# Look-up by folds, bits and predicated copies, and an identity matmul ahead of each pair's scores

### What is the reference?

```python
def _L1_attn_ref(x, Wqkv, Wo):          # 16 heads of 16
    ...
    scores = jnp.einsum('bhqd,bhkd->bhqk', q, k) / math.sqrt(D)
    scores = jnp.where(causal, scores, -jnp.inf)
    attn = jax.nn.softmax(scores, axis=-1)
    ...
def _L3_attn_ref(hidden_states, wq, wk, wv, wo):   # 32 heads of 8, no mask
    ...
def _L3_ffn_ref(x, lut, gate_idx, up_idx, down_idx):
    def _ghost_linear(x, idx, lut):
        w = lut[idx]                      # 16 values, idx 256 x 688
        return jnp.einsum('bsh,oh->bso', x, w)
    gate = _ghost_linear(x, gate_idx, lut)
    up = _ghost_linear(x, up_idx, lut)
    h = jax.nn.silu(gate) * up
    return _ghost_linear(h, down_idx, lut)
```

### What was edited?

The look-up of a chunk is made anew. ScalarE folds the index three times (absolute value of index minus a constant), GpSimd compares the index and the folded values with thresholds and so obtains four bits, ScalarE writes eight leaves (two table values each, chosen by the low bit as a linear function of it), and VectorE merges them with seven copies predicated on the other bits. There is one index buffer in place of two, and LUT_DONE ends the look-up in s3 in place of s6. The host orders the table by the folds' bits and pads indices with 0, and the down projection leaves out the padded rows. The weight ring of s0 has three buffers in place of four. In s2 and s6, ahead of the scores of each pair, TensorE multiplies the bf16 identity by itself, four times side by side (512 columns), into the first bank of the pair's buffer; the scores then start that bank anew.

```diff
-    RING = 4
+    RING = 3
...
+    CHUNK, LEAVES, MERGES, LAG = 384, 8, 7, 2
+    FOLDS = (-7.5, -4.0, -2.0)
+    THRESHOLDS = (8.0, 4.0, 2.0, 1.0)
+    MERGES_AFTER = {1: (0,), 3: (1, 2), 5: (3,), 7: (4, 5, 6)}
+    @staticmethod
+    def order():
+        entries = []
+        for leaf in range(16):
+            bits = [leaf >> k & 1 for k in range(4)]
+            value = bits[0] + 0.5
+            for fold, bit in zip((2.0, 4.0, 7.5), bits[1:]):
+                value = fold + value if bit else fold - value
+            entries.append(int(value))
+        return entries
...
+        self.count = 8 * (len(chunks) + 1) + 4
...
+    def due(self, slot, slots):
+        return [divmod(self.at + n, 8) for n in share(slot, early(slots), self.until - self.at)] if slot < early(slots) else []
+    def leaf(self, c, v):
+        return (self.x0[c % 2], self.y[0], self.xa, self.y[1], self.xb, self.y[0], self.xa, self.y[1])[v]
+    def fold(self, act, c, k):
+        if k == 0:
+            if c == 0:
+                act.wait_ge(self.set_up, 4)
+            act.wait_ge(self.loaded, 16 * (c + 1))
+        else:
+            act.wait_ge(self.fold_ready, 3 * c + k)
+        if c > 0:
+            act.wait_ge(self.compared, 4 * (c - 1) + k + 2)
+        of = self.index if k == 0 else self.folded[k - 1]
+        self.nc.scalar.activation(self.folded[k], of, ACT.Abs, bias=self.fold_bias[:, k:k + 1]).then_inc(self.fold_ready, 1)
...
+    def write_leaf(self, act, c, v):
+        if v == 0:
+            act.wait_ge(self.compared, 4 * (c + 1))
+            if c >= 2:
+                act.wait_ge(self.stored[c % 2], 16 * (c // 2))
+        free = {1: 7 * (c - 1) + 4, 2: 7 * (c - 1) + 6, 3: 7 * (c - 1) + 5, 4: 7 * c, 5: 7 * c + 1, 6: 7 * c + 3, 7: 7 * c + 2}.get(v, 0)
+        if free > 0:
+            act.wait_ge(self.merged, free)
+        self.nc.scalar.activation(self.leaf(c, v), self.low_bit[:, c % 2], ACT.Identity, scale=self.steps[:, v:v + 1],
+                                  bias=self.lut[:, 2 * v:2 * v + 1]).then_inc(self.leaf_ready, 1)
...
+    def scalar(self, act, slot, slots):
+        for c, v in self.due(slot, slots):
+            if 0 <= c - 1 < len(self.chunks):
+                self.write_leaf(act, c - 1, v)
+            if c < len(self.chunks) and v in (0, 2, 4):
+                self.fold(act, c, v // 2)
+    def merge(self, dve, c, k):
+        x0, y = self.x0[c % 2], self.y
+        to, of, bit = ((x0, y[0], 1), (self.xa, y[1], 1), (x0, self.xa, 2), (self.xb, y[0], 1), (self.xa, y[1], 1),
+                       (self.xb, self.xa, 2), (x0, self.xb, 3))[k]
+        if k in (2, 5, 6):
+            dve.wait_ge(self.merged, 7 * c + k)
+        else:
+            dve.wait_ge(self.leaf_ready, 8 * c + {0: 2, 1: 4, 3: 6, 4: 8}[k])
+        if k == 0:
+            dve.wait_ge(self.compared, 4 * (c + 1))
+        dve.copy_predicated(to, self.bit[:, c % 2, 3 - bit], of).then_inc(self.merged, 1)
+    def vector(self, dve, slot, slots):
+        for c, v in self.due(slot, slots):
+            c, v = divmod(8 * c + v - self.LAG, 8)
+            if 0 <= c - 1 < len(self.chunks):
+                for k in self.MERGES_AFTER.get(v, ()):
+                    self.merge(dve, c - 1, k)
...
+    def compare(self, pool, c, k):
+        if k == 0:
+            pool.wait_ge(self.loaded, 16 * (c + 1))
+            if c >= 2:
+                pool.wait_ge(self.merged, 7 * (c - 1))
+        else:
+            pool.wait_ge(self.fold_ready, 3 * c + k)
+        if k == 3 and c >= 2:
+            pool.wait_ge(self.leaf_ready, 8 * (c - 1))
+        of = self.index if k == 0 else self.folded[k - 1]
+        to = self.low_bit[:, c % 2] if k == 3 else self.bit[:, c % 2, k]
+        pool.tensor_scalar(to, of, self.THRESHOLDS[k], None, ALU.is_ge).then_inc(self.compared, 1)
...
-    def vector(self, dve, slot, slots):
-        for n in share(slot, early(slots), self.until - self.at) if slot < early(slots) else ():
-            c, v = divmod(self.at + n, self.lut_size)
-            sums = c * (self.lut_size - 1) + v
-            if v == 0:
-
-                dve.wait_ge(self.loaded[c % 2], 16 * (c // 2 + 1))
-
-                if c >= 2:
-                    dve.wait_ge(self.stored[c % 2], 16 * (c // 2))
-
-            elif sums > self.RING:
-                dve.wait_ge(self.added, sums - self.RING)
-            term = self.term[:, (sums - 1) % self.RING] if v else self.total[:, c % 2]
-            dve.tensor_scalar(term, self.index[:, c % 2], float(v), self.lut[:, v:v + 1], ALU.is_equal,
-                              ALU.mult).then_inc(self.made, 1)
+            if c > 0:
+                pool.wait_ge(self.fold_ready, 3 * (c - 1) + 1)
+                pool.wait_ge(self.compared, 4 * (c - 1) + 1)
+            pool.dma_start(self.index, self.chunks[c][0]).then_inc(self.loaded, 16)
     def gpsimd(self, pool, slot, slots):
-        for n in share(slot, early(slots), self.until - self.at) if slot < early(slots) else ():
-            c, v = divmod(self.at + n, self.lut_size)
-            sums = c * (self.lut_size - 1) + v
+        for c, v in self.due(slot, slots):
             if c == 0 and v == 0:
                 self.load(pool, 0)
-                self.load(pool, 1)
-            if v == 0:
-                continue
-
-            pool.wait_ge(self.made, self.at + n + 1)
-
-            if v > 1:
-                pool.wait_ge(self.added, sums - 1)
-            total = self.total[:, c % 2]
-            pool.tensor_tensor(total, total, self.term[:, (sums - 1) % self.RING], ALU.add).then_inc(self.added, 1)
-            if v == self.lut_size - 1:
-
-                self.load(pool, c + 2)
-
-                pool.wait_ge(self.added, sums)
-                pool.dma_start(self.chunks[c][1], total).then_inc(self.stored[c % 2], 16)
+                pairs = self.lut.rearrange("p (v two) -> p v two", two=2)
+                pool.tensor_tensor(self.steps[:], pairs[:, :, 1], pairs[:, :, 0], ALU.subtract).then_inc(self.set_up, 1)
+                for k, fold in enumerate(self.FOLDS):
+                    pool.memset(self.fold_bias[:, k:k + 1], fold).then_inc(self.set_up, 1)
+            if c < len(self.chunks) and v in (0, 1, 3, 5):
+                self.compare(pool, c, (0, 1, 3, 5).index(v))
+            if c < len(self.chunks) and v == 6:
+                self.load(pool, c + 1)
+            if v == 3 and 0 <= c - 2 < len(self.chunks):
+                pool.wait_ge(self.merged, 7 * (c - 1))
+                pool.dma_start(self.chunks[c - 2][1], self.x0[c % 2]).then_inc(self.stored[c % 2], 16)
...
+                rows = slice(0, min(P, hidden - m * P))
                 for t in range(TILES):
                     for wp, hp in products:
-                        last = pe.matmul(pD[par][:, t], h[:, hp, m, t * P:(t + 1) * P], w["down"][:, wp, m],
+                        last = pe.matmul(pD[par][:, t], h[rows, hp, m, t * P:(t + 1) * P], w["down"][rows, wp, m],
                                          start=m == 0 and t == 0 and (wp, hp) == products[0],
                                          stop=m == M - 1 and (wp, hp) == products[-1], skip_group_check=True)
...
                     pe.wait_ge(turned_parts, 2 * NT)
                 if p >= 2:
                     pe.wait_ge(max_ready, p - 1)
+                pe.matmul(pS[p % 2][:, 0], consts["ident_bf16"], consts["ident_bf16"].unsqueeze(1).to_broadcast([P, 4, P]), start=True,
+                          stop=True, skip_group_check=True)
                 for t, (at, start, end) in enumerate(spans):
...
             def split_hi(eng, slot, count):
+                slots.of_full_bodies(beside.scalar)(eng, slot, count)
                 for i in split_at(slot):
                     split.round_hi(eng, i)
...
-LUT_DONE = {"s0": 0.3, "fold": 0.3, "s1": 0.38, "s2": 0.62, "s3": 2 / 3, "s5": 0.75, "s6": 1.0}
+LUT_DONE = {"s0": 0.62, "fold": 0.62, "s1": 0.78, "s2": 0.86, "s3": 1.0, "s5": 1.0, "s6": 1.0}
...
-            split = SplitWeights(nc, mem, "split", split_pieces, [(bias[n][:], arrays[f"a0_{n}_bias"]) for n in bias], ring=4)
+            split = SplitWeights(nc, mem, "split", split_pieces, [(bias[n][:], arrays[f"a0_{n}_bias"]) for n in bias], ring=3)
...
-                                     lut.buffers[:, 6:8].bitcast(BF16), mem)
+                                     lut.buffers[:, 6:8].bitcast(BF16), mem, after=lambda sp: lut.wait_stored(sp, len(lut.chunks)))
...
-    a["f3_lut"] = on_every_partition(i["L3_ffn_lut"])
+    a["f3_lut"] = on_every_partition(i["L3_ffn_lut"][LookedUpWeights.order()])
```

More of the change, by code:

```diff
@@ L26 @@
 I32 = mybir.dt.int32
+U8 = mybir.dt.uint8
 ACT = mybir.ActivationFunctionType
@@ L271, with __init__ @@
     RING = 2
-    def __init__(self, m, name, matrices, raw, below):
-        self.matrices, self.raw, self.below = matrices, raw, below
+    def __init__(self, m, name, matrices, raw, below, after=None):
+        self.matrices, self.raw, self.below, self.after = matrices, raw, below, after
```

(61 more changed lines are left out.)

### What did one profiled run look like?

One profiled execution on the slowest core, in us unless ns is written; L12 is line 12 of the kernel. 1 busy time (PEld: TensorE's weight loads), 2 busy tenths in 40 slices (PEclk: granted clock), 3 DMA queues, 4 the chain that ended last, 5 costly groups with the idle time before them and its releaser, 6 DMA issues. The chain is left out here.

```text
span 696.8 us, 9972 instructions; the slowest of 8 cores (687.9 to 696.8 us)
## 1 busy us (share of the span) xinstructions
PE 529.9 (76%) x3578; PEld 438.2 (63%) x3578; DVE 476.8 (68%) x885; ACT 225.6 (32%) x401; POOL 284.0 (41%) x287
## 2 busy tenths in 40 slices
PE   2489999993689687679577697964766689998485
PEld 2489999993278675345466576753665455554485
DVE  1587888964756759968546589996685976753244
ACT  1443333330343235324243310000331545545231
POOL 0026555630614447757112373630463555541001
PEclk9999999998689986956888879987786655558898
DMA  8980121200011011120020200100101010000100
GB/s 173 218 282 2 59 95 46 69 1 1 0 33 54 1 61 54 32 81 25 1 66 16 69 0 24 45 24 2 38 23 47 1 46 24 12 1 12 45 1 32
DMA packets 13921, 31.61 MB, mean 45 GB/s; under 512 B 2736, under 2 KB 5936, under 8 KB 13488
## 3 DMA queue, kind: packets, MB, share of 16 engines
q1 hardware_dynamic: 12336, 26.25, 13.7%
q0 software_dynamic: 1536, 4.72, 1.9%
HBM read 28.08 MB, written 2.88 MB: 44 GB/s over the span
## 5 line engine op out<-in xcount | busy, mean ns | idle before, releaser
L373 POOL TENSOR_TENSOR all_lut_buffers<-all_lut_buffers 128x384 f32<-128x384 f32 x180 | 188.6, 1048 | 204.8 <-DVE all_lut_buffers L355 194.1
L355 DVE TENSOR_SCALAR all_lut_buffers<-all_lut_buffers,all_lut 128x384 f32<-128x384 int32 x192 | 96.4, 533 | 0.0
L553 PE MATMUL s_pH<-s_xT,all_of_ffn 128*128 128x256 f32 x368 | 58.3, 313 | 11.6 <-DVE s_xT L638 11.6
L553 PEld LDWEIGHTS s_pH<-s_xT,all_of_ffn 128*128 128x128 f32 x368 | 54.2, 220 | 13.4 <-DVE s_xT L638 13.4
L472 POOL TENSOR_TENSOR s_rstd<-s_mean_var,all_eps 128x2 f32<-128x2 f32 x16 | 3.4, 210 | 130.8 <-DVE s_mean_var L463 130.8
L1192 ACT ACTIVATE s_probs<-s_pST 128x1024 f32<-128x1024 f32 (+1 forms) x48 | 45.8, 954 | 33.1 <-PE s_pST L1088 17.2
L1269 DVE TENSOR_REDUCE s_q_pad<-s_pS 128x4 f32<-128x1024 f32 x32 | 39.1, 1221 | 19.0 <-PE s_pS L1069 18.8
L1069 PE MATMUL s_pS<-s_kT,s_qT 24*128 24x256 f32 (+1 forms) x192 | 33.9, 460 | 7.8 <-DVE s_q_pad L1269 5.7
L1970 PE MATMUL s_pQ<-s_xT,a_q 128*128 128x256 f32 x192 | 33.4, 317 | 8.4 <-DVE s_qT L2161 5.0
L1069 PEld LDWEIGHTS s_pS<-s_kT,s_qT 24*128 24x128 f32 (+1 forms) x192 | 21.2, 281 | 27.5 <-issue 17.3
L1109 PE MATMUL s_pV<-s_probs,s_v 128*32 128x256 f32 (+1 forms) x384 | 37.2, 527 | 1.4 <-ACT s_probs L1192 1.4
(11 more groups left out here) (229 smaller groups left out, 1201.5 us busy)
## 6 DMA issues: line engine op xcount, KB each, us to landing
a_split_raw<-in_a_q SPq DMA_DIRECT2D x4, 512.0 KB, 11.5
a_split_raw<-in_a_out SPq DMA_DIRECT2D x4, 512.0 KB, 7.0
all_shared<-in_f_act SPq DMA_DIRECT2D x1, 1024.0 KB, 9.8
all_shared<-in_f_mul SPq DMA_DIRECT2D x1, 1024.0 KB, 11.8
all_shared<-in_f_down SPq DMA_DIRECT2D x1, 1024.0 KB, 13.7
a_split_raw<-in_f_act SPq DMA_DIRECT2D x2, 512.0 KB, 6.1
a_split_raw<-in_f_mul SPq DMA_DIRECT2D x2, 512.0 KB, 8.5
a_split_raw<-in_f_down SPq DMA_DIRECT2D x2, 512.0 KB, 3.5
```

The costliest lines, as they stand in the source:

```text
L355: dve.tensor_scalar(term, self.index[:, c % 2], float(v), self.lut[:, v:v + 1], ALU.is_equal, ALU.mult).then_inc(self.made, 1)
L373: pool.tensor_tensor(total, total, self.term[:, (sums - 1) % self.RING], ALU.add).then_inc(self.added, 1)
L553: last = pe.matmul(bank[:, side], weights[:, wp, c, m * P:(m + 1) * P], xT[:, par, xp, c], start=side == 0 and c == 0 and (wp, xp) == prod ...
```

### What were the times without the change?

| | us |
|---|---|
| median of three runs (range) | 699.41 (696.04 to 702.74) |
| the profiled execution's own time, and its span | 698.55, 696.8 |
| PE, PEld busy in the span | 529.9, 438.2 |
| DVE, ACT, POOL busy | 476.8, 225.6, 284.0 |
| look-up: 192 DVE products, 180 POOL additions, busy | 96.4, 188.6 |
| busy in 0 to 160 us: PE, DVE, ACT, POOL | 133.53, 114.32, 54.26, 65.11 |

### What was predicted before the run?

The prediction took TensorE at half clock to bind the later attention stage, and VectorE part of the earlier one. From 699 us it took 10 (earlier stage), 22 (clock) and 2 (between), added 5 (first stages): 670 us, between 644 and 706.

### Faster or slower?

Change in run time: +1.7%.

The changed kernel takes 710.33 us (median of four runs, 707.95 to 713.02) against 701.08 for the kernel before in the same comparison: a ratio of 1.0168, interval 1.0119 to 1.0217. (Ratios here are taken between executions in the chip's usual, faster state alone, so they are not the quotients of the medians.) It is slower by about 12 us, although VectorE and GpSimd have far less to do: VectorE's busy time fell from 476.8 to 424.5 us and GpSimd's from 284.0 to 153.1, while ScalarE's rose from 225.6 to 298.2.

The account below looks back on a forecast made before the run.

Parts of the forecast that it names:

- The step that failed: the clock: Later (grouped) attention stage: identity matmul lifts the clock for a good part; 22 us gained after its own cost.
- a risen clock would have paid: Head pairs: some 85 of 95 us TensorE-bound at half clock; all at full clock would save 42 us.
- The prediction's strongest way to the other side: Whole kernel: clock stays at 0.50, matmuls and ScalarE's work cost time, about 711 us; slower by over 1% had chance 0.16.
- the 14 us: Grouped attention, if the clock stays at 0.50: 32 matmuls of up to 0.45 us stretch the TensorE-bound loop by 14 us.
- 10 us lost in the first stages: First stages, in the case that gave about 711 us: ScalarE's new work delays them by 10 us.
- 10 to 12 of relief: Whole kernel, in the case that gave about 711 us: relief of 10 to 12 us set against the losses.
- 5 us lost over the first four stages: First four stages: TensorE waits for ScalarE's casts behind new small operations; 5 us lost, shorter weight ring included.
- the ring: First-stage weight ring, three buffers in place of four: a loss counted within the 5 us, without its own figure.
- 0.48 was estimated: ScalarE look-up: 132 new small operations of about 0.48 us each, some 63 us, most in the first stage.
- its few products: Feed-forward between the two attention stages: loses its few one-hot products on VectorE, 2 us gained.
- given 10 us: Causal attention: 44 products give way to about seven predicated copies; 10 of 27 us counted, VectorE binding only partly.

### Why was the prediction wrong?

**The main cause.** The change is slower by 12 us because the identity matmul in front of each pair's scores adds 14 us to the grouped attention, and because the first stage loses 16.5 us. Without the identity matmuls the changed kernel took 700.5 us, no different from the kernel before (ratio 1.0002), and with them alone the kernel before took 715.0 (ratio 1.0217). In the first stage, about 6 us come from a ring of three weight buffers (the kernel before with that alone: 166.0 us in place of 160.2) and about 10 from the look-up's merges on VectorE (with merges of 16 columns the changed kernel's 176.7 us fell to 166.6). Three stages win 18 us, most of it 9.5 in the feed-forward ahead of the grouped attention and 6.6 in the causal attention, the grouped attention gets 3.5 from the products that leave it, and the other three lose 7. (These are medians by stage, which sum to 16 us.)

**The step that failed: the clock.** The prediction let the identity matmul lift the clock of the grouped attention for a good part of it, and counted 22 us gained; the stage lost 10.5. The granted clock there was 0.50, the 1.2 GHz level, from 560 to 610 us on all cores before the change, on seven of eight after it and with the matmuls alone, and on five of eight without them. The matmul then costs its whole length at that level: 14.0 us over 32 pairs is 0.44 us each, and eight pairs within a stretch at 0.50 took 27.43 us with it and 24.01 without, 0.43 us each (513 cycles of 1.2 GHz for 512 columns). The trace lists 0.60 us for one; the ends of matmuls are modelled there, and the stage's time decides. That a risen clock would have paid was right: on the one core where it was at 1.00 for 41.1 us of this stage in place of 20.5, with the matmuls alone, the stage took 132.3 us in place of 141.7. The Trainium skill, in "TensorE: Matmul & The Clock Gate", Part 1, says that the gate sets its ratio by how busy the array has been recently. The trace does not show it in that plain form: TensorE was busy for 10.00 of 10 us from 570 to 580 on core 7 of the changed kernel and the clock stayed at 0.50, so a full busy time in the profile is no sign that the clock will rise.

**What was at hand for the other answer.** The prediction's strongest way to the other side gave 711 us, and the time was 710.3. It rested on the causal attention, where mask matmuls of the same kind, with twice the columns per pair, ran while the clock was at 0.50 at 310 us before. For the grouped attention it had the clock and the 14 us right, and was weighed too low. That its total is right too is in part luck: it counted 10 us lost in the first stages and 10 to 12 of relief, and the runs showed 23.6 us lost in the four stages that lost time otherwise and 21.8 of relief, so two errors of 10 to 14 us cancel.

**The same matmul did raise the clock in the causal attention.** With the identity matmuls alone, that stage was at 1.00 for 69.5 us in place of 49.1, and its mean granted clock went from 0.73 to 0.83, with masks of twice the columns there all along. So the row at 310 us does not show that such matmuls do nothing; it happened to point the right way for the other stage. The causal attention took as long as before (105.9 us, where it was 106.4), with the matmuls' own length and VectorE's work in it. Why the clock rose in one stage and not in the other was not tried and stays open.

**Relief where TensorE binds.** The products left the grouped attention, 23.1 us of VectorE and 46.8 us of GpSimd, and the stage went from 127.5 to 124.0 us without the identity matmuls: 3.5 us. TensorE had been 93% busy there from 600 to 610 us and in the changed kernel was 100% busy. In a stretch at 0.50 eight pairs took 24.34 us in the kernel before, with the products, and 24.01 in the changed kernel without the identity matmuls. VectorE's wait for scores went from 19.0 to 42.8 us in the changed kernel, which is where its freed time ended.

**The first stages: the right worry, mostly the wrong engine and a quarter of the size.** The prediction counted 5 us lost over the first four stages, the ring included, and put it down to ScalarE's new work ahead of TensorE's casts. The first stage alone lost 16.5 and the next 4.4; of the two behind, the causal attention's gain was counted apart, and the other gained 2.2: 18.7 us lost where 5 were counted. ScalarE's new operations were not small either, 0.70 us for a leaf and 0.60 for a fold where 0.48 was estimated. Yet they turned out to matter less than VectorE's. With the leaves cut to 16 columns, ScalarE's leaf time from 60 to 140 us went from 30.1 to 16.5 us and the stage gained 3.7; with the leaves written where nothing makes them wait, it gained 2.8; with only the merges cut to 16 columns, 25.2 us of VectorE down to 9.1, and ScalarE left with all its work, it gained 10.1. These gains overlap and do not add. The reason is visible in TensorE's own waits in the changed kernel from 60 to 140 us:

```profile
PE s_pOut L2154 <- DVE s_oT L2230: 3.6, 3, 1.4
PE s_pST L2113 <- DVE s_max_row L2238: 2.9, 3, 1.2
PE s_pV L2127 <- ACT s_probs L2208: 1.2, 1, 1.2
PE s_pS L2097 <- DVE s_neg_max L2270: 0.4, 1, 0.4
```

Of 8.1 us, 6.9 name VectorE; before the change all of TensorE's waits in that stretch were 1.9 us. VectorE was busy for 69.0 of 80 us there before the change and for 68.9 after it, with less of the attention done. A merge took 0.66 us there where a product took 0.44, and the merges come in runs of two and three, so maxima and remainders of the attention stand behind up to 1.9 us of look-up. A piece of the timeline of the changed kernel (core 7; start, length, engine):

```profile
82.85 1.85 DVE L419 COPY_PREDICATED all_lut_buffers<-all_lut_bit,all_lut_buffers 128x384 f32<-128x384 uint8 x3
...
84.10 0.71 ACT L397 ACTIVATE all_lut_buffers<-all_lut_low_bit,all_lut,all_lut_steps 128x384 f32<-128x384 bf16 x1 [1.09 <-DVE all_lut_buffers L419]
...
84.71 0.60 ACT L384 ACTIVATE all_lut_buffers<-all_lut_buffers,all_lut_fold_bias 128x384 bf16<-128x384 bf16 x1
...
85.22 0.56 ACT L2185 CAST s_oT<-s_pT 128x512 fp32r<-128x512 f32 x1
...
85.81 0.69 DVE L2230 TENSOR_TENSOR s_oT<-s_pT,s_oT 128x512 fp32r<-128x512 f32 x1 [1.12 <-ACT s_oT L2185]
...
86.56 1.70 PE L2154 MATMUL s_pOut<-a_out,s_oT 128*128 128x256 f32 x12 [1.43 <-DVE s_oT L2230]
```

Three merges hold VectorE, a leaf waits for them, the attention's cast stands behind the leaf and a fold, the remainder behind the cast, and TensorE waits 1.43 us. This road by way of ScalarE's wait is the one that writing the leaves aside closes, and it is the smaller part of the loss (2.8 us). Whether the greater part comes from the longer copies as such or from their coming in runs was not tried.

**The ring.** The prediction named it and gave it no figure. A load waits until VectorE has split the piece in its buffer, so with three buffers less is under way. With that alone the first stage of the kernel before took 5.8 us longer: from 20 to 40 us the DMA engines of one core were busy for 0.68 of the time in place of 0.89, and TensorE waited 9.8 us for its first head in place of 3.3.

**Gains that were mis-sized.** The feed-forward ahead of the grouped attention was given 2 us for "its few products" and gained 9.5, from 42.0 to 32.5. In the span that it took before, VectorE was busy for 28.48 us, and in the shorter one after for 16.66; the difference, 11.8 us, is close to the gain. The products were sixteen, 7.7 us (first line: before). Much of the rest is in instructions that stayed and became shorter, such as the twelve of the second line (before) and the third (after), while GpSimd's busy time went from 18.96 us to 1.92:

```profile
L355 DVE TENSOR_SCALAR all_lut_buffers<-all_lut_buffers,all_lut 128x384 f32<-128x384 int32 x16 | 7.7, 505 | 0.0
...
L658 DVE TENSOR_TENSOR s_h<-s_h 128x256 fp32r<-128x256 f32 x12 | 7.5, 623 | 0.2 <-ACT s_h L615 0.2
```

```profile
L745 DVE TENSOR_TENSOR s_h<-s_h 128x256 fp32r<-128x256 f32 x12 | 5.0, 416 | 0.2 <-ACT s_h L702 0.2
```

That is a reading of the two traces and was not tried by itself. The causal attention was given 10 us and gained 6.6, a term that was too large; its 16 identity matmuls show no net cost (99.8 us with them, 99.2 without, within cores that differ by up to 15 us). The 4.4 us lost in the feed-forward behind the first stage were not taken apart; with merges of 16 columns 2.6 of them were left.

### What carries over to other kernels?

Before a matmul that is to warm the clock is kept, time it by itself in each stage and read the granted clock over the whole stage: here the same matmul raised it in one stage and not in another. Where the stage is TensorE-bound, a matmul that does not lift the clock costs its whole length in every turn of the loop. Work moved off an engine is worth only what that engine was holding up: 23 us of VectorE were worth 3.5 where TensorE was bound, and in another stage 11.8 us less of VectorE went with a gain of 9.5. Background work is priced by the length of what must wait behind it on its in-order engine, so look at which engine the critical waits name before the total busy time of each; and a ring that is cut to make room should be timed by itself.

### What did the runs show of the hardware?

- At a granted clock of 0.50, TensorE was busy for 68.3 of 69 us (560 to 629 us, core 7 of the changed kernel) with matmuls that use 24 or 25 rows and values of 32 columns, and with a bf16 identity of 128 rows by 512 columns in each pair (32 of them in 92 us).
- In the causal attention the same identity in each pair took the time at a granted clock of 1.00 from 49.1 to 69.5 us of 106.
- In the grouped attention 20.6 us more at 1.00 on one core went with a stage shorter by 9.4 us, 0.46 us for each.
- The same VectorE operation of 128x256 took 0.62 us in a stage in which GpSimd was busy for 18.96 of 41.9 us, and 0.42 in the same stage with GpSimd busy for 1.92 of 32.4.
- A predicated copy of 128x384 f32 under a uint8 mask took 0.66 us on VectorE in the first stage and 0.59 in the causal attention; at 16 columns it took 0.22. The tensor-scalar product of that size, from int32 to f32, took 0.44 and 0.75 in the same two stages.
- A ScalarE activation of 128x384 from bf16 to f32 with scale and bias by partition took 0.70 us, and at 16 columns still 0.39, so more than half of it is not paid by the column.
